# Zero-filled tables for the row broadcasts of layer 0, and another order around its transition matrices

### Which function is being tuned?

```python
Xw = X @ Wv + bv
sj = Xw @ aw[:d, 0]
si = Xw @ aw[d:, 0]
e = leaky_relu(sj[:, None, :] + si[:, :, None] + ab[0], negative_slope=0.2)
alpha_matrix = A * exp(e)
transition = alpha_matrix / (sum(alpha_matrix, axis=-1, keepdims=True) + 1e-12)
H, Xk = 0, X
for k in range(3):
    H = H + Xk @ Wk[k] + bk[k]
    Xk = einsum('bij,bjd->bid', transition, Xk)
return relu(H)
```

### What does the change do?

`aw` and `bk` are loaded into tables of 128 rows that VectorE has filled with zeros, and the broadcast matmuls take all 128 rows of ones and of the table. The loads on ScalarE's queue wait for the clearing. The edge constant is one matmul of three columns, which ScalarE adds up as it halves them. The sum of the hop biases is made right behind the broadcast of `aw`. In the loop the transition of pair p + 1 is turned behind hop 1 of pair p + 2, and the steps of ScalarE and VectorE that belong to it are moved accordingly; `transition(1)` moves behind `y1_low(0)`, and the low part of the adjacency from the end of turn 1 into turn 2.

```diff
--- before.py
+++ after.py
@@ -70,7 +70,7 @@
 
         with ExitStack() as early:
             raw.append(sb("raw2", [P, C, D], stack=early))
-            edge_rows = sb("edge_rows", [1, 3 * D + 2], stack=early)
+            bv_row = sb("bv_row", [1, D], stack=early)
         slot4 = sb("w_gcn2_v2", [P, 2, C, D], F32R)
         w_gcn2 = w_v2 = slot4
 
@@ -81,7 +81,7 @@
         q2T = sb("q2T", [P, 2, C, 2 * P], F32R)
 
         rw_partial = sb("rw_partial", [P, D])
-        hop_rows = sb("hop_rows", [3, D])
+        aw_rows = sb("aw_rows", [P, 2, D])
         edge_raw = sb("edge_raw", [P, C, 2])
         qk3_raw = sb("qk3_raw", [P, C, P])
 
@@ -125,7 +125,7 @@
         def pair_cols(n=1):
             return [col(n) for _ in range(PAIRS)]
 
-        half_edge_const, minus_half, pad, sums, const2 = col(), col(), col(), col(4), col()
+        half_edge_const, edge_parts_out, minus_half, pad, sums, const2 = col(), col(3), col(), col(), col(4), col()
         bq_col, bk_col, kb_col = col(C), col(C), col(C)
         edge_sums, rowsum0, inv0 = pair_cols(EDGE_COLS), pair_cols(), pair_cols()
         row_sum2, rowbias2, rowsum2, inv2 = (pair_cols() for _ in range(4))
@@ -147,7 +147,8 @@
         second_y2_parts = ((bank[6][:, BANK - LEAD:BANK], slice(0, LEAD)),
                            (bank[7][:, 0:D - LEAD + EDGE_COLS], slice(LEAD, D + EDGE_COLS)))
         second_s_ps = bank[7][:, D - LEAD:D - LEAD + EDGE_COLS]
-        aw_ps, bias_hop_ps, edge_const_ps = bank[4:6], bank[6], bank[7][:, 0:1]
+        aw_ps, bias_hop_ps, edge_const_ps = bank[4:6], bank[6], bank[7][:, 0:3]
+        bk_rows, edge_parts = bq_row, sums[:, 1:4]
 
         def edge_bc_ps(p):
             return bank[0][:, 0:N] if p == 0 else bank[6][:, 0:N]
@@ -194,7 +195,7 @@
         s_x_loaded = [sem(f"x_loaded{p}") for p in range(PAIRS)]
         s_xT_loaded = [sem(f"xT_loaded{i}") for i in range(2)]
         names = """
-            aw_loaded rows_loaded bias_loaded consts_loaded adj_loaded out_stored
+            rows_cleared aw_loaded rows_loaded bias_loaded consts_loaded adj_loaded out_stored
             pool_const w_hi w_lo_dve w_lo_pool dve_setup ones_ready small_ready edge_raw edge_hi edge_weights
             edge_sums rows_mm rows_out
             set_mm set_hi set_out row_weights qk3_hi qk3_lo key_bias
@@ -328,6 +329,7 @@
             for dst, b in ((bq_col, bq2), (bk_col, bk2)):
                 sp.dma_start(dst, b.rearrange("(c p) -> p c", p=P), allow_slow_non_contiguous=True) \
                     .then_inc(s["consts_loaded"], 16)
+            sp.wait_ge(s["rows_mm"], 3)
             load_row(bq_row, bq2, s["consts_loaded"])
             sp.dma_start(qk3_raw[:], Wqk3T.rearrange("(c p) n -> p c n", p=P)).then_inc(s["consts_loaded"], 16)
             for p in range(3, PAIRS):
@@ -457,19 +459,16 @@
 
                 pe.wait_ge(s["aw_loaded"], 16)
                 for a in range(2):
-                    mm(aw_ps[a], ones[0:1, :], edge_rows[0:1, a * D:(a + 1) * D], start=True, stop=True) \
+                    mm(aw_ps[a], ones[:], aw_rows[:, a, :], start=True, stop=True) \
                         .then_inc(s["rows_mm"], 1)
 
             def broadcast_edge_const():
                 pe.wait_ge(s["edge_sums"], 1)
-                mm(edge_const_ps, ones[0:1, :], sums[0:1, 1:2], start=True, stop=False)
-                mm(edge_const_ps, ones[0:1, :], sums[0:1, 2:3], start=False, stop=False)
-                mm(edge_const_ps, ones[0:1, :], edge_rows[0:1, 3 * D:3 * D + 1], start=False, stop=True) \
-                    .then_inc(s["rows_mm"], 1)
+                mm(edge_const_ps, ones[:], edge_parts, start=True, stop=True).then_inc(s["rows_mm"], 1)
 
             def sum_hop_biases():
                 pe.wait_ge(s["rows_loaded"], 16 * 3)
-                mm(bias_hop_ps, ones[0:3, :], hop_rows[0:3, :], start=True, stop=True).then_inc(s["rows_mm"], 1)
+                mm(bias_hop_ps, ones[:], bk_rows[:], start=True, stop=True).then_inc(s["rows_mm"], 1)
 
             def wait_x0T(p):
                 pe.wait_ge(s["x0T_hi"], p + 1)
@@ -480,11 +479,11 @@
                 def arrived(c, p):
                     if p == 0:
                         if c == C - 1:
-                            sum_hop_biases()
                             broadcast_edge_const()
                         wait_split(pe, HOP1, c)
                     elif c == 0:
                         broadcast_edge_vectors()
+                        sum_hop_biases()
                     if c == 0:
                         wait_x0T(p)
 
@@ -587,11 +586,11 @@
                 if p == 0:
                     edge_broadcast(1)
                 hop2(p + 2)
-                turn_trans(p + 1)
                 if p + 3 == PAIRS:
                     turn1(0)
                 mix_hop0(p)
                 hop1(p + 2)
+                turn_trans(p + 1)
                 edge_broadcast(p + 2)
                 if p + 3 == PAIRS:
                     turn1(1)
@@ -903,23 +902,30 @@
             def load_row(dst, b, loaded):
                 act.dma_start(dst, b.rearrange("(a n) -> a n", a=1)).then_inc(loaded, 16)
 
-            act.dma_start(edge_rows[0:1, 0:2 * D], aw0.rearrange("n b -> b n")).then_inc(s["aw_loaded"], 16)
-            load_row(edge_rows[0:1, 2 * D:3 * D], bv0, s["rows_loaded"])
-            load_row(edge_rows[0:1, 3 * D:3 * D + 1], ab0, s["rows_loaded"])
-            act.dma_start(hop_rows[:], bk0).then_inc(s["rows_loaded"], 16)
+            load_row(bv_row[:], bv0, s["rows_loaded"])
+            act.wait_ge(s["rows_cleared"], 1)
+            act.dma_start(aw_rows[0:1].rearrange("a b n -> a (b n)"), aw0.rearrange("n b -> b n")).then_inc(s["aw_loaded"], 16)
+            act.wait_ge(s["rows_cleared"], 2)
+            load_row(edge_parts[0:1, 2:3], ab0, s["rows_loaded"])
+            act.dma_start(bk_rows[0:3, :], bk0).then_inc(s["rows_loaded"], 16)
             x0T_high(0)
             high_chunk(HOP1, 0)
             x0T_high(1)
             for c in range(1, C):
                 high_chunk(HOP1, c)
+                if c == HALF:
+                    high(bias_hop[:], bias_hop_ps, s["rows_mm"], 3, s["rows_out"])
             high_chunk(HOP2, 0)
-            high(bias_hop[:], bias_hop_ps, s["rows_mm"], 3, s["rows_out"])
+            high_chunk(HOP2, 1)
             act.wait_ge(s["rows_mm"], 4)
-            nc.scalar.activation(half_edge_const, edge_const_ps, ACT.Copy, scale=0.5).then_inc(s["rows_out"], 1)
+            nc.scalar.activation(edge_parts_out, edge_const_ps, ACT.Identity, scale=0.5, accum_out=half_edge_const) \
+                .then_inc(s["rows_out"], 1)
             edge_split(0)
-            for c in range(1, C):
-                high_chunk(HOP2, c)
-                edge_split(c)
+            high_chunk(HOP2, 2)
+            edge_split(1)
+            high_chunk(HOP2, 3)
+            edge_split(2)
+            edge_split(3)
             high_chunk(HOP0, 0)
             high_chunk(HOP0, 1)
             edge_columns(0)
@@ -931,16 +937,17 @@
             y2_high(1)
             x0T_high(2)
             trans_high(0)
-            edge_exp(1)
             for p in range(PAIRS - 2):
                 y1_high(p)
-                trans_high(p + 1)
+                if p == 0:
+                    edge_exp(1)
                 edge_columns(p + 2)
                 y2_high(p + 2)
                 if p + 3 < PAIRS:
                     x0T_high(p + 3)
                 else:
                     x1T_high(0)
+                trans_high(p + 1)
                 if p == 1:
 
                     act.wait_ge(s["adjT_loaded"], 16)
@@ -1222,6 +1229,9 @@
                                              op0=ALU.mult, op1=ALU.add, accum_out=kb_col[:, c:c + 1]))
 
             ve.memset(ones[:], 1.0).then_inc(s["ones_ready"], 1)
+            ve.memset(aw_rows[:], 0.0).then_inc(s["rows_cleared"], 1)
+            ve.memset(sums, 0.0)
+            ve.memset(bk_rows[:], 0.0).then_inc(s["rows_cleared"], 1)
             link(ve.memset(same_graph[:], 0.0))
             for g in HALVES:
                 last = ve.memset(same_graph[g, g], 1.0)
@@ -1254,7 +1264,7 @@
             dve.wait_ge(s["rows_mm"], 2)
             dve.wait_ge(s["rows_loaded"], 16 * 3)
             for a in range(2):
-                link(ve.tensor_tensor_reduce(out=junk[0:1, :], in0=edge_rows[0:1, 2 * D:3 * D], in1=aw_ps[a][0:1, :],
+                link(ve.tensor_tensor_reduce(out=junk[0:1, :], in0=bv_row[:], in1=aw_ps[a][0:1, :],
                                              scale=1.0, scalar=0.0, op0=ALU.mult, op1=ALU.add,
                                              accum_out=sums[0:1, 1 + a:2 + a]))
             ve.memset(pad, 0.0).then_inc(s["edge_sums"], 1)
@@ -1267,10 +1277,16 @@
             y2_low(1)
             trans_low(0)
             x0T_low(2)
-            transition(1)
             for p in range(PAIRS - 2):
                 y1_low(p)
-                trans_low(p + 1)
+                if p == 0:
+                    transition(1)
```

(15 more changed lines are left out.)

### What does the profiler show before the change?

The page is one execution under the profiler, slowest core; times in us unless marked ns, Lnnn a source line. Parts: engine busy times, 40 slices in busy tenths (PEclk is TensorE's granted clock), DMA queues, the critical chain, the costliest instruction groups (busy, mean ns, idle before and its releaser), DMA issues.

```text
span 308.9 us, 4768 instructions; the slowest of 8 cores (307.0 to 308.9 us)
## 1 busy us (share of the span) xinstructions
PE 298.0 (96%) x1658; PEld 255.4 (83%) x1658; DVE 216.6 (70%) x608; ACT 131.7 (43%) x295; POOL 87.4 (28%) x94
## 2 busy tenths in 40 slices
PE   7999999999999999999999999999999999999990
PEld 4687788888888888888878888888989898999990
DVE  2844667767676775778795334588787878698775
ACT  3375316432444545446432245544424434346543
POOL 3144021122214009915660006534013131311111
PEclk9599999999999999999999999999999999999997
DMA  7999394032203100404404000000000000001113
GB/s 187 307 337 225 66 253 162 3 101 55 82 2 75 61 2 1 136 0 138 132 6 138 0 1 2 0 0 2 0 2 1 0 2 0 2 1 36 66 47 127
DMA packets 13140, 21.30 MB, mean 69 GB/s; under 512 B 2359, under 2 KB 3127, under 8 KB 13116
## 3 DMA queue, kind: packets, MB, share of 16 engines
q1 hardware_dynamic: 12960, 20.85, 23.3%
q10 hardware_dynamic: 156, 0.14, 0.2%
HBM read 18.89 MB, written 2.10 MB: 68 GB/s over the span
## 4 chain that ended last, share of the span: by engine, by line
PE 88%; DVE 6%; ACT 2%; issue 2%; DMA 1%; DVEq 0%; ACTq 0%
PE bank L433 50%; PE bank L452 10%; PE bank L670 7%; PE bank L423 6%; PE bank L444 6%; PE bank L645 4%; PE bank L693 2%; DMA xT_raw<-in_xT_dram 1%; PE bank L460 1%; DVE blocks L1126 1%; ACT xs L849 1%; DVE featT L1118 1%; DVE cols L1131 1%; PE bank L694 1%; DVE xs L1415 1%
## 5 line engine op out<-in xcount | busy, mean ns | idle before, releaser
L835 ACT ACTIVATE nodes<-bank 128x512 fp32r<-128x512 f32 (+1 forms) x49 | 28.6, 586 | 73.5 <-PE bank L433 61.7
L1118 DVE TENSOR_TENSOR nodes<-bank,nodes 128x512 fp32r<-128x512 f32 x40 | 27.6, 691 | 32.1 <-ACT nodes L835 31.7
L433 PE MATMUL bank<-w_hop_q_v_qk,featT 128*128 128x320 f32 (+1 forms) x264 | 49.8, 338 | 0.0
L375 POOL TENSOR_TENSOR cols<-cols 128x1 f32<-128x1 f32 x32 | 18.4, 577 | 109.9 <-DVE cols L1138 109.9
L433 PE MATMUL bank<-w_gcn_v,featT 128*128 128x512 f32 x192 | 47.7, 397 | 0.0
L433 PEld LDWEIGHTS bank<-w_hop_q_v_qk,featT 128*128 128x128 f32 x264 | 41.9, 188 | 3.3
L433 PEld LDWEIGHTS bank<-w_gcn_v,featT 128*128 128x128 f32 x192 | 35.6, 188 | 8.1
L433 PE MATMUL bank<-w_hop_edge_gcn,featT 128*128 128x512 f32 (+2 forms) x240 | 42.1, 328 | 0.0
L433 PEld LDWEIGHTS bank<-w_hop_edge_gcn,featT 128*128 128x128 f32 x240 | 36.0, 189 | 4.7
L849 ACT ACTIVATE xs<-xs,cols 128x512 f32<-128x512 f32 (+1 forms) x32 | 25.3, 804 | 18.0 <-DVE cols L1143 18.0
L433 PE MATMUL bank<-w_gcn_m,featT 128*128 128x512 f32 x96 | 24.2, 401 | 0.0
(11 more groups left out here) (147 smaller groups left out, 505.4 us busy)
## 6 DMA issues: line engine op xcount, KB each, us to landing
raw<-in_L_gnn_Wk_dram SPq DMA_DIRECT2D x12, 256.0 KB, 8.8
raw<-in_L_gnn_W_dram SPq DMA_DIRECT2D x12, 256.0 KB, 8.7
xT_raw<-in_xT_dram SPq DMA_DIRECT2D x8, 256.0 KB, 5.2
xs<-in_x_dram SPq DMA_DIRECT2D x8, 256.0 KB, 7.9
out_dram<-xs SPq DMA_DIRECT2D x7, 256.0 KB, 2.0
raw<-in_L_gnn_Wv_dram SPq DMA_DIRECT2D x4, 256.0 KB, 8.7
raw<-in_L_gnn_Wq_w_dram SPq DMA_DIRECT2D x4, 256.0 KB, 3.9
raw<-in_L_gnn_Wk_w_dram SPq DMA_DIRECT2D x4, 256.0 KB, 3.9
```

The lines of the kernel that those rows point to most:

```text
L375: nc.gpsimd.tensor_tensor(rstd[layer][p], var_eps[layer][p], minus_half, ALU.pow) \
L433: last = mm(dst, featT[:, p % IN_FLIGHT, a, c, :], w[:, b, c, cols], start=c == 0 and i == 0, stop=stop and c == C - 1 and i == 2)
L835: return nc.scalar.activation(dst, src, ACT.Copy)
L1118: ve.tensor_tensor(dst, src, high.bitcast(F32), ALU.subtract).then_inc(done, 1)
```

### How long did it take before?

| | |
|---|---|
| time, median of 3 runs | 311.22 us (310.75 to 326.21) |
| the profiled execution | 310.99 us |
| span of its slowest core (0) | 308.9 us |
| spans of all cores | 307.0 to 308.9 us |
| mean granted clock, core 0 / core 3 | 0.983 / 0.987 |
| PE busy, core 0 | 298.0 us (96%) |
| DVE busy, core 0 | 216.6 us (70%) |
| ACT busy, core 0 | 131.7 us (43%) |

### What did the forecast say?

TensorE was taken to bound the kernel where the change acts. Core 0 gains 3.4 us, short-dip cores 1.3 to 2 us, their slowest setting about 2.5 us less: 308.7 us, 8 in 10 between 306.5 and 311.2 us.

### What happened to the run time?

The edit saved 1.1% of the run time.

Measured side by side, the changed kernel takes 0.989 of the time before (95% interval 0.9867 to 0.9913): 3.4 us less than 311.22 us, between 2.7 and 4.1 us. Its own runs have a median of 307.4 us (307.08 to 309.0). The plain median of before in that comparison, 318.65 us, holds three executions of 326 us that are left out of the ratio.

A forecast was written before the change was run, and what follows sets the result against it.

The forecast's parts named there:

- The low clock follows the one-row broadcasts, and 128 rows should prevent it.: TensorE before hop 1: 128-row broadcasts keep the clock up, returning 2.4 us on core 0's hop 1, about 1.6 elsewhere.
- The rival: Start, before hop 1: clock falls anyway as work is thin, late table load and rows stay; about 312 us, no chance given.
- Core 0 gains 3.4 us.: Whole kernel on core 0: sum of clock, broadcast, constant and loop gains less late-start and weight-wait losses, 3.4 us.
- 0.3 us was allowed for all such waits: TensorE: faster matmuls will meet some waits for weights, a loss of 0.3 us.
- The cores with the short fall gain only 1.3 to 2 us, and the slowest of them sets the time, 2.5 us less.: Cores like core 3, with a shorter low-clock stretch: gain 1.3 to 2 us; the slowest sets about 2.5 us less.
- The 1.6 us for the clock: Start, on cores like core 3: full-row broadcasts keep the clock up, returning about 1.6 us.
- the late start: First conversion: delayed by clearing and the later table load, losing 0.4 us on core 0, up to 0.9 us elsewhere.
- The cleared tables and the late table load cost 0.4 us on core 0 and up to 0.9 us elsewhere.: Start: row DMAs wait for clearing, table load then ends near 4.6 us, after the first conversion's 4.21 us.
- The loop order gives 0.6 us.: Between 30 and 120 us of core 0: transitions behind first-hop eviction return about half of TensorE's 1.3 us idle, 0.6 us.

The follow-up runs named there:

- the second profile of the changed kernel: The changed kernel, unchanged, profiled again on the chip where the new loop order alone was timed; ratio to before 0.9895 (0.9839 to 0.9951).

### Why the prediction came out near the time, and what it had wrong

The forecast was 2.5 us less, 308.7 us; measured is 3.4 us less, with the mechanism that was forecast and two terms mis-sized. The main cause of the gain is TensorE's granted clock at the start of layer 0. When the two broadcasts of `aw` read one row of the array, the clock fell to 0.50 (1.2 GHz) during or behind them on all eight cores; with 128 rows, 127 of them zeros, it stays at 1.00 (2.4 GHz). Narrowing the rows again in the changed kernel put the time back to 0.9988 of before, from 0.989; widening only the `aw` rows in the kernel before gave 0.994, where the same table read by one row gave 1.0014. Why a one-row matmul lowers the clock no run shows.

- *The low clock follows the one-row broadcasts, and 128 rows should prevent it.* Right. Over four profiles each, kernels with one-row broadcasts fell to 0.50 before 18 us on 29 of 32 cores, kernels with full rows on 1 of 32, and there ahead of the broadcasts. The rival, that the clock would fall all the same because work is thin before hop 1, did not happen: the changed kernel idles longer there (1.02 us for 0.74 us on core 0) and keeps its clock. The Trainium skill, in "TensorE: Matmul & The Clock Gate", section "What's actually happening", says that the chip sets the clock by how busy the array has lately been. The profile's busy time doesn't show that here: behind the one-row matmuls it read 2.00 of 2.00 us, and the clock was at half.
- *Core 0 gains 3.4 us.* Near, 3.7 us, in part because errors cancelled. From the first broadcast to the last matmuls of hop 1, where 3.5 us was counted (2.4 for hop 1, 0.8 for the broadcasts, 0.3 for the constants), it went from 10.35 to 6.20 us, a gain of 4.15 us. Off that go 0.17 us of later start (0.4 us was counted), 0.8 us waiting behind hop 1 (0.70 us of it in one wait for ScalarE's first edge weights, where 0.3 us was allowed for all such waits) and 0.1 us ahead of the first transition product; the rest of the kernel gave 0.63 us.
- *The cores with the short fall gain only 1.3 to 2 us, and the slowest of them sets the time, 2.5 us less.* This is the step that failed, in size. Six cores had the short fall; between the two profiles five of them gained 2.3 to 3.5 us and one 1.7 us. From the first broadcast to the last matmuls of hop 1 they gained 2.4 to 2.6 us, where 1.9 us was counted. The 1.6 us for the clock was right (1.5 us). What the changed matmuls save at full clock was not: 0.3 us was counted, for the tiny constants alone. That stretch is 7.21 us with narrow rows and no fall, and 6.20 us in the changed kernel: 1.0 us, of which the constants are 0.5 us (0.65 us from the first of them to the next group before, 0.14 us after), and widening the `aw` rows 0.3 us (7.21 against 6.91 us). The other 0.2 us goes with the bias matmul, widened and moved, which no run changed alone. The second term that was off is the late start, below. (By its own terms the forecast adds up to 1.3 to 1.8 us for these cores, not 2.)
- *The cleared tables and the late table load cost 0.4 us on core 0 and up to 0.9 us elsewhere.* Too much: the mechanism is there (the load ends near 4.5 us and sets the first conversion on seven cores), but the broadcasts start only 0.31 us later on average. Before, seven cores had waited for the input's DMA or the first weights after the table load, and that wait hid part of it. Clearing only the table of `aw`, in the kernel before, gave 1.0014 (0.9989 to 1.0038), no difference that can be told from noise.
- *The loop order gives 0.6 us.* Right in the trace: 0.63 us less on core 0, and 0.5 to 0.6 us on every core, from the first transition product to the last matmul group, in spite of a new wait of 0.65 us. Put into the kernel before by itself, the new loop order gave the same 0.6 us there and timed 0.9967 (0.9939 to 0.9995), so up to 1.9 us isn't excluded by time. With the changed start it is worth only 0.2 us in the trace, and there one of the two waits that it removes is gone already.

Because the short-fall cores gained more than was forecast, all eight now end within 0.7 us of each other, and the time is 3.4 us less instead of 2.5 us. Not settled: why the low clock lasts for 1.5 us of loss on some cores and 3.1 us on others, and why 3 of 32 cores escape it with narrow rows. Those three had idled 1.04 to 1.14 us ahead of their first product, but two others with 1.04 and 1.05 us fell.

### What carries over to other kernels?

Look at the granted clock right behind any matmul that uses few rows: a busy TensorE is not proof that the clock is up, and here two small broadcasts made fifteen large matmuls slower. Filling the table of `aw` with zeros to 128 rows cost VectorE 0.9 us of clearing in an idle time and the kernel no time that could be measured (at most 1.2 us by the interval); reading its 128 rows instead of one gave 2.3 us back. When the cores of one kernel show the same disturbance in different lengths, add up the gain core by core, and count what remains once it is gone too: the maximum moves to the core with the most of it left.

### What did the runs show of the hardware that was not expected?

- Full rows don't guarantee the clock: on one core that idled 1.96 us before its first product the clock was at 0.50 from about 8 to 11 us in a kernel with 128 rows.
- There is another, milder fall. In the profiles of all five kernels with an altered start or loop order, and in the second profile of the changed kernel, on the two chips of the experiments, some cores had a clock of 0.81 for a part of the time from 16 to 40 us, where the first profiles of the two kernels had none. It came to narrow and to full rows alike, and to the old and the new start and loop order, so it is not tied to the change. In the second profile of the changed kernel three cores with the long form of it span 306.0 to 306.4 us, and two without it 305.3 and 305.6 us. The Trainium skill, in "TensorE: Matmul & The Clock Gate", section "Seeing it yourself", describes a limiter that takes a die to 13/16 of the clock, 81.2%, when three or more of its cores run dense matmuls. The level agrees with the 0.81 of these windows. The rest agrees in part. The Trainium skill says there that the limit holds while the load lasts; here the clock was back at 1.00 from 40 us on, with TensorE as busy as before (8.00 of 8.00 us between 40 and 48 us on core 4 of the second profile of the changed kernel). The Trainium skill also says there that the whole die goes; here cores 0 to 3 did in five of the six profiles and cores 4 to 7 in three, and in the others one pair of neighbours (0 and 1, or 6 and 7) fell without the other pair of its die.
- A single VectorE instruction can take over four times its usual time. The first `rw_partial` product of a core took 4.87 or 4.88 us instead of 1.12 us on 6 of 64 profiled cores, near 125 us, and TensorE then waited 1.34 to 1.36 us. It came in five profiles, of narrow and full rows alike, and in four of them on the slowest core; none of it was in the first profiles of the two kernels. What delays it no run shows. It makes the times of single executions less sure than the traces of the start.
